# Attention with windows and global tokens, then a gated feed-forward part: the prologue in another order

## The chip, the cores and the metric

One Trainium2 chip; the program runs on 8 cores, each on its own half of one of four sequences, with nothing exchanged between them. The metric is the device time in microseconds of the slowest core, as a median over runs.

## The reference

`x` is 4 x 2048 tokens of 256 features in float32, with 16 heads of 16.

```python
loc = einsum('bnihd,bnjhd->bnihj', qw, kw) * scale        # windows of 128 tokens, 16 per sequence
scores = zeros(...); scores[window n, window n] = loc     # all other scores are 0, not minus infinity
gi = arange(0, S, S // 64)                                # 64 global tokens, one in 32
scores[gi, :, gi] += gq . gk * scale
attn = softmax(scores over all 2048 keys)
x = layernorm(x + (attn @ v) @ wo.T + bo)
xr, xk = mixes of x and x shifted by one token
x = layernorm(x + sigmoid(xr @ W_r.T) * (relu(xk @ W_k.T)**2 @ W_v.T))
```

A query so has three parts in its softmax: its own window, the tokens outside it (each with a score of 0, so their values enter as one plain sum), and, for the four global tokens of a window, a correction on the 64 global keys.

## The kernel before, in words

Each core holds 1024 tokens of its own: 8 windows in 4 chunks (`x_sb`, two windows each). It also needs from the other half of its sequence the sum of all tokens (`xoT` gives it, 1024 KB into `xo_sb`, a part of `x1T`), the global tokens (`xg_sb`) and, for the shift by one token, the last token of that half, worked out in full (the halo, functions with `halo` and `h_` in their names). The engines run hand-written queues in program order and meet at semaphores; no scheduler moves anything.

Prologue. Weights and tokens are split into a high and a low part (`WH`, `WL`, `xh`, `xl`), and `unit(U)` on PE (L484) makes queries (U even) or keys (U odd) of chunk U // 2 in twelve matmuls. ACT (`first_part`, `second_part`), DVE (`rest_of`, L1149) and DVE or POOL (`third_part`) cut the result into three bf16 parts, and SP copies the parts in six DMAs a unit into stacks (`load_stack`, L376), from which one matmul a head gives the scores at float32 accuracy. `v_unit(w)` makes the values of a window; DVE or ACT copies them to `va_all`.

The global tokens run beside it: queries and keys (`global_projections`, L530), masked keys `k_diag`, scores in bank S, then `gs1`, `gs2`, their maximum `g_neg` (`g_max`), exponentials, the difference `gc`, transposes (`global_transposed`), the product with the global values `gv` (`global_numerators`), and the result `g_out`. Both `g_neg` and `g_out` reach `cor`, one row in 32 of 128 partitions, by way of `cor_dram`. The sums of each window (`sums_of`), of the other half (ACT, L953) and their differences give `xrest`; its product with `W["v"]` (`v_rest`, L586) gives the values outside each window, `vr_sb`, which go to `vrest_dram` and from there to all partitions of `vrest` (`load_vrest`, L395).

Steps. Step s takes scores and maxima of window s (`scores`, `maximum`, L1174; bank S has two halves, so a matmul group waits for the maximum two before it), the transposed scores, exponentials and the product with the values of window s - 1, and attention, output product, sum and layer norm of window s - 2 (`attention`, `first_sum`, L1337), with the feed-forward part behind. The maxima go over POOL (`m_parts`), a transpose and ACT (`mT`) into the stack, by a DMA (`load_maxima`). POOL's `others(t)` (L1563) multiplies `vrest` and `cor` into `t_rest` and `t_cor` and adds them to `other`, which `attention(t)` needs; its first one waits for `vrest_in[0]` and `cor_in`. POOL's `x_and_bias(w)` (L1593) makes `x_bo`, which `first_sum(w)` needs. `first_sum(0)` writes the first y; DVE's maxima of window 3 are queued behind it, its statistics and `halo_sum`. Steps from 3 on are not touched by the change.

SP is one queue: what waits on it holds up every transfer behind it. ACT issues one DMA of its own (L901).

## Time and profile before

| what | us |
| --- | --- |
| median of 3 runs (lowest, highest) | 124.92 (124.41, 125.48) |
| the profiled execution, its own time | 124.83 |
| its span on the slowest core (core 3) | 123.1 |
| PE, DVE busy | 106.1 (86%), 95.6 (78%) |
| POOL, ACT busy | 71.2 (58%), 68.4 (56%) |

The span runs from the first to the last instruction of a core; the time of the execution also has what lies around it, here 1.7 us. A busy share is a mean over stages with different limits, so it names no bound by itself: a stage is read from the wait that ends last in it.

### The profile page before, as it was taken

The numbers are of one execution on the slowest core, as the hardware profiler recorded it, in microseconds if no ns is written. First come the engines' busy times: TensorE is split into PE (matmuls) and PEld (weight loads), VectorE is DVE, ScalarE is ACT, GpSimd is POOL, SyncE is SP. The second block draws the span as 40 slices with busy tenths as digits, with TensorE's granted clock in tenths as the row PEclk, the third lists the DMA queues.
The fourth block names the chain that finished last, engine by engine and source line by source line (L and its number), as shares of the span: only waits on it lengthen the run. The fifth ranks groups of instructions, "written<-read, shape, count | busy, mean of one in ns | idle before, by whom it ended". The sixth has DMA issues, their size and how long they took to land.

```text
span 123.1 us, 2952 instructions; the slowest of 8 cores (119.7 to 123.1 us)
## 1 busy us (share of the span) xinstructions
PE 106.1 (86%) x1004; PEld 83.6 (68%) x1004; DVE 95.6 (78%) x212; ACT 68.4 (56%) x165; POOL 71.2 (58%) x165
## 2 busy tenths in 40 slices
PE   6979969799968896999589999999999997997920
PEld 4669936789636795677469687786786766785700
DVE  5386899976597968596998979498895579787981
ACT  4047857972039454669237458576487691735530
POOL 7910639121202459747757674589788697753581
PEclk9999999999999999999976999999999999999996
DMA  2989699875525594475474300410000101010113
GB/s 11 265 239 307 173 224 224 177 199 156 162 41 173 114 321 184 111 213 151 139 205 132 94 0 0 128 51 3 3 5 3 43 3 43 5 43 0 45 48 122
DMA packets 11841, 14.03 MB, mean 114 GB/s; under 512 B 2057, under 2 KB 9650, under 8 KB 11826
## 3 DMA queue, kind: packets, MB, share of 16 engines
q1 hardware_dynamic: 11682, 13.58, 40.4%
q10 hardware_dynamic: 144, 0.26, 0.6%
q8 instruction: 8, 0.13, 0.5%
q14 instruction: 7, 0.06, 0.2%
HBM read 6.33 MB, written 1.09 MB: 60 GB/s over the span
## 4 chain that ended last, share of the span: by engine, by line
DVE 31%; PE 30%; DMA 15%; issue 7%; POOL 6%; ACT 5%; SPq 3%; POOLq 1%; DVEq 0%
DMA w_v<-wv 7%; DVE smax L1176 6%; DMA vrest<-vrest_dram 5%; PE A L456 5%; PE B L456 4%; DMA cor_dram<-g_out 3%; PE V L680 3%; PE S L651 3%; DVE rest L1306 3%; DVE rest L1155 3%; PE C L467 2%; PE C L456 2%; PE T L456 2%; DVE num L1328 2%; PE T L668 2%
## 5 line engine op out<-in xcount | busy, mean ns | idle before, releaser
L1176 DVE TENSOR_REDUCE smax<-S 128x4 f32<-128x512 f32 x32 | 20.9, 685 | 4.8 <-PE S L651 4.3
L980 ACT ACTIVATE pT<-T 128x512 f32<-128x512 f32 x32 | 17.7, 589 | 4.1 <-PE T L668 4.0
L680 PE MATMUL V<-pT,va_all 128*32 128x128 f32 x256 | 10.7, 279 | 0.0
L1551 POOL TENSOR_TENSOR rs<-ve,minus_half 128x1 f32<-128x1 f32 x16 | 9.2, 574 | 1.3
L1096 ACT ACTIVATE av<-V 128x512 f32<-128x512 f32 x8 | 4.8, 597 | 9.1 <-PE V L680 9.1
L1541 POOL TENSOR_TENSOR ve<-mv,eps 128x1 f32<-128x1 f32 x16 | 3.7, 233 | 9.6 <-DVE mv L1348 7.7
L456 PE MATMUL B<-w_o,attT 128*128 128x256 f32 x32 | 8.8, 399 | 0.3
L1612 POOL CAST m_parts<-negm 128x16 bf16<-128x16 f32 x8 | 1.8, 221 | 12.2 <-DVE negm L1392 12.0
L456 PE MATMUL A<-rest,w_k 128*128 128x256 f32 (+1 forms) x40 | 8.1, 345 | 0.7 <-DVE rest L1306 0.7
L680 PEld LDWEIGHTS V<-pT,va_all 128*32 128x32 f32 x256 | 6.2, 109 | 3.6 <-issue 2.5
L456 PEld LDWEIGHTS A<-rest,w_k 128*128 128x128 f32 x40 | 6.4, 190 | 2.1 <-DVE rest L1306 1.5
L1575 POOL TENSOR_TENSOR t_rest<-vrest,e_zero 128x272 f32<-128x272 f32 x8 | 5.6, 701 | 2.8 <-DMA vrest<-vrest_dram 2.8
L1008 ACT ACTIVATE rest<-A 128x512 f32<-128x512 f32 (+1 forms) x5 | 2.6, 512 | 8.3 <-PE A L456 8.3
L456 PEld LDWEIGHTS B<-w_o,attT 128*128 128x128 f32 x32 | 5.4, 189 | 2.5 <-issue 2.1
L1597 POOL TENSOR_TENSOR x_bo<-xt_sb,bo_row 128x256 f32<-128x256 f32 x8 | 6.0, 750 | 1.9 <-DMA xt_sb<-x_tok 1.9
L1581 POOL TENSOR_TENSOR other<-t_rest,t_cor 128x272 f32<-128x272 f32 x8 | 6.3, 788 | 0.6
L1342 DVE TENSOR_TENSOR y<-B,x_bo 128x256 f32<-128x256 f32 x8 | 3.3, 416 | 4.3 <-PE B L456 4.3
L1306 DVE SCALAR_TENSOR_TENSOR rest<-step_x,mu,x1T 128x256 f32<-128x256 f32 (+1 forms) x10 | 6.2, 655 | 0.6 <-POOL step_x L1630 0.3
L668 PE MATMUL T<-stack0q,stack0k 98*128 98x128 bf16 x64 | 5.5, 220 | 1.2 <-ACT pT L980 0.7
L651 PE MATMUL S<-stack0k,stack0q 96*128 96x128 bf16 x64 | 5.6, 220 | 0.8 <-DVE smax L1176 0.8
L1027 ACT ACTIVATE x_sb<-y,shift,rs 128x256 f32<-128x256 f32 x6 | 3.6, 597 | 4.4 <-POOL shift L1555 4.4
L927 ACT ACTIVATE parts<-rest 128x512 bf16<-128x512 f32 x8 | 4.9, 626 | 1.9 <-DVE rest L1155 1.9
(249 smaller groups left out, 321.0 us busy)
## 6 DMA issues: line engine op xcount, KB each, us to landing
stack0q<-parts SPq DMA_DIRECT2D x12, 128.0 KB, 4.3
stack0k<-parts SPq DMA_DIRECT2D x12, 128.0 KB, 4.5
x1T<-xoT SPq DMA_DIRECT2D x1, 1024.0 KB, 10.1
xt_sb<-x_tok SPq DMA_DIRECT2D x2, 512.0 KB, 4.6
out<-parts SPq DMA_DIRECT2D x8, 128.0 KB, 1.7
vrest<-vrest_dram SPq DMA_DIRECT2D x1, 816.0 KB, 6.5
x_sb<-xT SPq DMA_DIRECT2D x3, 256.0 KB, 10.5
stack1q<-parts SPq DMA_DIRECT2D x6, 128.0 KB, 2.4
```

The source lines that it names most:

```text
L456: last = mm(dst, lhs(kc), rhs(kc), start=(kc == 0), stop=(kc == KC - 1))
L651: last = mm(S[:, g % 2, WIN * i:WIN * (i + 1)], q[0:SROWS, h, tok], k[0:SROWS, h, tok], start=True, stop=True)
L668: last = mm(T[:, g % 2, WIN * i:WIN * (i + 1)], k[0:TROWS, h, tok], q[0:TROWS, h, tok], start=True, stop=True)
L680: last = mm(V[32 * i:32 * (i + 1), WIN * g:WIN * (g + 1)], va_all[:, w, VW * h:VW * h + 32], pT[:, w % 2, h, :], start=True, stop=True)
L927: fn(parts[:, p, slot(kind, 1), :], rest[:, p, :], ACT.Identity).then_inc(part2, 1)
L980: fn(pT[:, t % 2, GH * n:GH * (n + 1), :], T[:, n % 2, :].rearrange("p (h q) -> p h q", h=GH), ACT.Exp, scale=SCALE).then_inc(exp_done, 1)
L1176: v.tensor_reduce(smax[:, w % 2, GH * n:GH * (n + 1)], S[:, n % 2, :].rearrange("p (h k) -> p h k", h=GH), AX.X, ALU.max, negate=True).the ...
L1306: last = v.scalar_tensor_tensor(mixed[:, kc, 0:WIN * n], step_x[:, kc, 0:WIN * n], mu[:, which, kc:kc + 1], x1T[:, kc, WIN * first:WIN * ( ...
L1551: scale = g_.tensor_tensor(rs[:, p, :], ve[:, p, :], minus_half[:, :], ALU.pow)
L1575: chain.link(g_.tensor_tensor(t_rest[:, :].rearrange(h3, h=HEADS), vrest[:, t, :].rearrange(h3, h=HEADS), ez, ALU.mult))
L1581: g_.tensor_tensor(other[:, p, :], t_rest[:, :], t_cor[:, :], ALU.add).then_inc(other_done, 1)
L1597: g_.tensor_tensor(x_bo[:, w % 2, :], xt_sb[:, w % XW, :], bo_row[:, :], ALU.add).then_inc(x_bo_done, 1)
```

## The change

The queries of the global tokens move ahead of unit 0 on PE, and the halo's own query is made with them (33 columns, `gq` column 0); the keys move between units 0 and 1. `xg_sb` is fetched from ACT's queue and is a wider tile: its last columns are `xrest`, so one product of 73 rows gives the global values and the values outside each window, and one copy brings both to `gv`. The value units use banks V, B, A, C (then B, V), and ACT copies six of the eight. Of `xoT` only the last 128 columns come early; the other 896 and the last chunk of x are issued behind stack0. `g_neg` and `g_out` go straight from SBUF to `cor`; the own global tokens are ordered so that this is one pattern, and `same` is a copy of `hmask`. DVE gives two passes over the global scores and `h_qd` to POOL. In step 0 and 1 PE, ACT, DVE and POOL run in another order. In the diff, lines of "..." stand for what is left out; eight blanks of indentation are taken off.

```diff
+xg_sb = sb("xg_sb", [128, KC, VROW + NW + 1])
...
+gq = sb("gq", [128, KC, 1 + GOWN])
...
+gv = sb("gv", [GLOB + NW + 1, HEADS, VW])
...
+xrest = xg_sb[:, :, VROW:VROW + NW + 1]
+vr_sb = gv[GLOB:GLOB + NW + 1].rearrange("p h d -> p (h d)")
...
-    return proj_bank(w) if w < NW - 2 else C
+    return (V, B, A, C, B, V, C, C)[w]
+def max_bank(w):
+    return S[:, 0] if w else T[:, 1]
...
-    sp.dma_start(xg_sb[:, :, :], xgT).then_inc(g_in, 16)
     sp.dma_start(W["v"][:, :, :], wv).then_inc(wv_in, 16)
     sp.dma_start(bv_col[:, :], bv).then_inc(bv_in, 16)
-    sp.dma_start(xo_sb, xoT).then_inc(xo_in, 16)
-    for c in range(2, NCH):
-        sp.dma_start(x_sb[:, c, :, :], xT[c]).then_inc(x_in[c], 16)
+    sp.dma_start(xo_sb[:, :, TOK - WIN:TOK], xoT[:, :, TOK - WIN:TOK]).then_inc(xo_halo_in, 16)
+    sp.dma_start(x_sb[:, 2, :, :], xT[2]).then_inc(x_in[2], 16)
...
+    sp.dma_start(x_sb[:, 3, :, :], xT[3]).then_inc(x_in[3], 16)
+    sp.dma_start(xo_sb[:, :, 0:TOK - WIN], xoT[:, :, 0:TOK - WIN]).then_inc(xo_in, 16)
+    sp.wait_ge(g_max, 1)
+    sp.wait_ge(cor_zero, 1)
+    for g in range(KC):
+        sp.dma_start(cor[0:WIN:GAP, :, NV + HB * g:NV + HB * (g + 1)], g_neg[GOWN * g:GOWN * (g + 1), :]
+                     ).then_inc(neg_in, 16)
     sp.dma_start(W["o"][:, :, :], wo).then_inc(wo_in, 16)
...
-        sp.dma_start(cor_dram[:, NV + HB * g:NV + HB * (g + 1)], g_neg[GOWN * g:GOWN * (g + 1), :]).then_inc(neg_out, 16)
     load_stack(2)
-    sp.wait_ge(neg_out, 16 * KC)
-    sp.wait_ge(cor_zero, 1)
-    sp.dma_start(cor[0:WIN:GAP, :, NV:COR], cor_dram[:, NV:COR].rearrange("(w r) f -> r w f", r=GPW)
-                 ).then_inc(neg_in, 16)
+    load_maxima(0)
+    sp.dma_start(xt_sb[:, :, :], x_tok[:, 0:XW, :]).then_inc(xt_in[0], 16)
     load_stack(3)
-    load_maxima(0)
...
-    sp.wait_ge(g_row, 1)
-    sp.dma_start(cor_dram[:, 0:NV], g_out[:, :]).then_inc(cor_out, 16)
     sp.wait_ge(vr_done, 2)
     sp.dma_start(vrest_dram, vr_sb[1:NW + 1, :]).then_inc(vr_out, 16)
-    sp.dma_start(xt_sb[:, :, :], x_tok[:, 0:XW, :]).then_inc(xt_in[0], 16)
-    sp.wait_ge(cor_out, 16)
-    sp.dma_start(cor[0:WIN:GAP, :, 0:NV], cor_dram[:, 0:NV].rearrange("(w r) f -> r w f", r=GPW)
-                 ).then_inc(cor_in, 16)
+    load_maxima(1)
     sp.wait_ge(vr_out, 16)
     load_vrest(0)
-    load_maxima(1)
+    sp.wait_ge(g_row, 1)
+    sp.dma_start(cor[0:WIN:GAP, :, 0:NV], g_out[:, :]).then_inc(cor_in, 16)
     load_vrest(1)
...
+    def global_queries():
...
+        n = 1 + GOWN
...
+            last = project(T[:, 0, n * g:n * (g + 1)], lambda kc: W["q"][:, kc, 128 * g:128 * (g + 1)],
+                           lambda kc: xg_sb[:, kc, 0:n])
+        last.then_inc(g_proj, 1)
...
-        pe.wait_ge(g_v, 1)
+        pe.wait_ge(vr_done, 1)
+        pe.wait_ge(h_T, 2)
...
+    def halo_keys():
+        pe.wait_ge(xo_halo_in, 16)
+        pe.wait_ge(g_qk, 4)
...
+            last = project(T[:, 1, WIN * g:WIN * (g + 1)], lambda kc: W["k"][:, kc, cols],
+                           lambda kc: xo_sb[:, kc, halo])
...
+        pe.wait_ge(va_done, 6)
...
+        project(V[0:GLOB + NW + 1, 0:HID], lambda kc: xg_sb[:, kc, 1:VROW + NW + 1], lambda kc: W["v"][:, kc, :]
+                ).then_inc(vr_proj, 1)
...
+        pe.wait_ge(mT_sb, 1)
...
+        pe.wait_ge(va_done, 5)
+        pe.wait_ge(h_diag, 1)
...
+        if w == 0 and g == 1:
             pe.wait_ge(bias_done, 1)
...
+    global_queries()
     unit(0)
+    global_keys()
     unit(1)
-    global_projections()
     unit(2)
+    global_scores()
     unit(3)
-    global_scores()
     v_unit(0)
     v_unit(1)
-    pe.wait_ge(wv_in, 16)
-    project(V[0:GLOB, 0:HID], lambda kc: xg_sb[:, kc, :], lambda kc: W["v"][:, kc, :]).then_inc(g_vp, 1)
     v_unit(2)
     v_unit(3)
-    halo_qk()
+    halo_keys()
     halo_v()
     scores(0, 0)
     scores(0, 1)
-    global_transposed()
     unit(4)
     scores(0, 2)
-    global_numerators()
     scores(0, 3)
+    unit(5)
+    v_unit(4)
+    global_transposed()
+    scores(1, 0)
+    max_transposed(0)
+    scores(1, 1)
+    v_unit(5)
+    halo_scores()
+    scores(1, 2)
     value_bias()
+    scores(1, 3)
     v_rest()
-    max_transposed(0)
-    unit(5)
-    scores(1, 0)
-    scores(1, 1)
-    scores(1, 2)
-    scores(1, 3)
-    halo_scores()
     scores_T(0, 0)
     scores_T(0, 1)
+    halo_transposed()
     scores_T(0, 2)
+    max_transposed(1)
+    global_numerators()
     scores_T(0, 3)
-    max_transposed(1)
-    v_unit(4)
-    times_v(0, 0)
-    times_v(0, 1)
-    v_unit(5)
-    times_v(0, 2)
-    times_v(0, 3)
+    for g in range(NG):
+        times_v(0, g)
     for s in range(2, NW + 1):
         t, o, l = s - 1, s - 2, s - 3
         ffn = [w for w in range(NW) if FFN_STEP[w] == s]
         if s < NW:
             scores(s, 0)
             scores(s, 1)
...
+    act.dma_start(xg_sb[:, :, 0:1 + GLOB], xgT).then_inc(g_in, 16)
...
-    high_x(1)
     act.wait_ge(b_in, 16)
-    first_part(0)
-    high_w("v")
-    first_part(1)
-    second_part(0)
-    second_part(1)
...
+        fn(gq[:, g, :], T[:, 0, (1 + GOWN) * g:(1 + GOWN) * (g + 1)], ACT.Identity, bias=b_col[:, 0, g:g + 1]
            ).then_inc(g_qk, 1)
+    first_part(0)
+    high_x(1)
+    act.wait_ge(g_proj, 2)
     for g in range(KC):
...
+        fn(gk[:, g, :], T[:, 1, GLOB * g:GLOB * (g + 1)], ACT.Identity, bias=b_col[:, 1, g:g + 1]).then_inc(g_qk, 1)
+    second_part(0)
+    first_part(1)
+    high_w("v")
+    second_part(1)
     first_part(2)
     first_part(3)
     second_part(2)
+    act.wait_ge(dve_const, 1)
+    value_copy(0)
+    value_copy(1)
     second_part(3)
     high_x(2)
...
+    value_copy(2)
+    value_copy(3)
+    act.wait_ge(g_arg1, 1)
+    fn(gs1, gs1, ACT.Exp, scale=SCALE)
+    act.wait_ge(h_proj, 1)
...
+    act.wait_ge(g_arg2, 1)
+    fn(gs2, gs2, ACT.Exp, scale=SCALE).then_inc(g_exp, 1)
+    high_x(3)
+    first_part(4)
...
+    act.wait_ge(xo_halo_in, 16)
...
+    value_copy(4)
...
+    rest_of(0)
     low_x(1)
-    sums_of(0)
-    rest_of(0)
-    rest_of(1)
-    third_part(0)
-    third_part(1)
...
+    dve.wait_ge(g_qk, 3)
     v.tensor_tensor(k_diag[:, 0, :, :], gk[:, 0, :].unsqueeze(1).broadcast_to([128, HB, GLOB]),
                     hmask[:, :].unsqueeze(2).broadcast_to([128, HB, GLOB]), ALU.mult).then_inc(g_diag[0], 1)
+    third_part(0)
+    rest_of(1)
+    third_part(1)
     rest_of(2)
-    sums_of(1)
     rest_of(3)
-    v_out(0)
...
-    v_out(1)
     dve.wait_ge(g_max, 1)
-    v.tensor_tensor(gs2, gs2, neg, ALU.add).then_inc(g_arg2, 1)
...
-    dve.wait_ge(dve_const, 4)
-    v.tensor_copy(gv[:, :, 0:HEAD], V[0:GLOB, 0:HID].rearrange("p (h d) -> p h d", h=HEADS)).then_inc(g_v, 1)
-    sums_of(2)
-    dve.wait_ge(g_exp, 1)
-    v.tensor_tensor(gc, gs2, gs1, ALU.subtract).then_inc(g_cor, 1)
-    sums_of(3)
+    sums_of(0)
     maximum(0, 0)
-    dve.wait_ge(xo_in, 16)
...
+    sums_of(1)
+    def rest_sums():
+        sums_of(2)
+        maximum(1, 0)
+        sums_of(3)
+        maximum(1, 1)
+        halo_maxima()
+        dve.wait_ge(xo_halo_in, 16)
...
+        v.tensor_tensor(xrest, xbat[:, :].unsqueeze(2).broadcast_to([128, KC, NW + 1]), xwin[:, :, :],
+                        ALU.subtract).then_inc(xrest_done, 1)
...
+        v.tensor_copy(gv[:, :, 0:HEAD], V[0:GLOB + NW + 1, 0:HID].rearrange("p (h d) -> p h d", h=HEADS)
...
+                if s == 1 and n == 2:
+                    dve.wait_ge(bias_mm, 1)
+                    dve.wait_ge(row_in, 16 * N_ROW)
+                    v.tensor_tensor(bo_row[:, :], T[:, 1, 0:HID], bo_row[:, :], ALU.add).then_inc(bias_done, 1)
+                    halo_probabilities()
             if s == 0:
-                dve.wait_ge(neg_in, 16)
+                dve.wait_ge(neg_in, 16 * KC)
             dve.wait_ge(smax_done, NG * (s + 1))
...
         if s == 0:
+            rest_sums()
+        if s == 1:
+            v_rest()
+            rest_of(4)
             dve.wait_ge(g_num, 1)
             v.tensor_copy(g_out[:, :], B[0:GOWN, 0:NV]).then_inc(g_row, 1)
-            v_rest()
-            dve.wait_ge(bias_mm, 1)
...
-            rest_of(4)
             rest_of(5)
-            halo_maxima()
-            v_out(4)
-            halo_probabilities()
-            v_out(5)
...
+    for g in range(KC):
+        last = g_.tensor_tensor(h_qd[:, g, g:HEADS:KC], hmask[:, :], gq[:, g, 0:1].broadcast_to([128, HB]), ALU.mult)
+    last.then_inc(h_diag, 1)
...
+    pool.wait_ge(g_max, 1)
+    neg = g_neg[:, :].unsqueeze(2).broadcast_to([2 * GOWN, HB, GLOB])
+    g_.tensor_tensor(gs2, gs2, neg, ALU.add).then_inc(g_arg2, 1)
+    pool.wait_ge(g_exp, 1)
+    g_.tensor_tensor(gc, gs2, gs1, ALU.subtract).then_inc(g_cor, 1)
...
-        if s == 1:
+        if s == 2:
+            third_part(4)
+        if 0 <= t and s <= 4:
+            others(t)
+        if s == 2:
             pool.wait_ge(bias_done, 1)
             x_and_bias(0)
             g_.tensor_tensor(h_x[:, :], h_x[:, :], bo_row[0:1, :], ALU.add).then_inc(h_xbo_done, 1)
-        if 0 <= t and s <= 4:
-            others(t)
-        if s == 1:
-            third_part(4)
         if 0 <= o and s <= 4:
```

PE at the head of its queue, before (T<-xg_sb,w_q are the global queries, A and B<-xh,wh_q are unit 0, C<-xh,wh_k is unit 1):

```order
L782 MATMUL V<-m_parts 128x256 x25
L480 MATMUL A<-xh,wh_q 128x256 [waits wh_done_q,xh_done]
L480 MATMUL A<-xh,wh_q 128x256
...
L467 MATMUL C<-xh,wl_k 128x256 x2
L456 MATMUL T<-xg_sb,w_q 128x32 [waits wq_in,g_in]
L456 MATMUL T<-xg_sb,w_q 128x32 x3
L456 MATMUL T<-xg_sb,w_k 128x64 [waits wk_in]
L456 MATMUL T<-xg_sb,w_k 128x64 x3
L467 MATMUL A<-xh,wh_q 128x256 [waits rest_done,wh_done_q,xh_done]
```

and now:

```order
L795 MATMUL V<-m_parts 128x256 x25
L453 MATMUL T<-xg_sb,w_q 128x33 [waits wq_in,g_in]
L453 MATMUL T<-xg_sb,w_q 128x33 x3
L477 MATMUL A<-xh,wh_q 128x256 [waits wh_done_q,xh_done]
L477 MATMUL A<-xh,wh_q 128x256
...
L477 MATMUL B<-xl,wh_q 128x256 x2
L453 MATMUL T<-xg_sb,w_k 128x64 [waits wk_in]
L453 MATMUL T<-xg_sb,w_k 128x64 x3
L464 MATMUL C<-xh,wh_k 128x256 [waits wh_done_k,xh_done]
```

The queries have moved from behind unit 1 to the very front, with their wait for `g_in`; the keys stand between units 0 and 1.

DVE around the copies of the values outside the windows, before (vr_sb and vrh_sb are the copies, smax<-S a window maximum, bo_row the output bias):

```order
L1236 TENSOR_TENSOR xrest<-xbat,xwin 128x18 [waits dve_seq]
L1176 TENSOR_REDUCE smax<-S 128x4 [waits s_mm] x2
L1392 TENSOR_TENSOR negm<-smax,cor 128x16 [waits smax_done,neg_in]
L1396 COPY g_out<-B 32x272 [waits g_num]
L1241 COPY vr_sb<-V 9x16x16 [waits vr_proj]
L1243 COPY vrh_sb<-V 1x256
L1400 TENSOR_TENSOR bo_row<-T,bo_row 128x256 [waits row_in,bias_mm]
L1176 TENSOR_REDUCE smax<-S 128x4 [waits s_mm] x2
```

and now (the copies are gv<-V and vrh_sb<-V, h_den to h_p the halo's probabilities):

```order
L1246 TENSOR_TENSOR xg_sb<-xbat,xwin 128x2x9 [waits dve_seq]
L1189 TENSOR_REDUCE smax<-S 128x4 [waits s_mm]
L1400 TENSOR_TENSOR bo_row<-T,bo_row 128x256 [waits row_in,bias_mm]
L1265 SCALAR_TENSOR_TENSOR h_den<-h_p,h_sum 16x1 [waits h_exp]
L1268 RECIPROCAL h_rden<-h_den 16x1 [waits dve_seq]
L1270 TENSOR_SCALAR h_p<-h_p,h_rden 16x129 [waits dve_seq]
L1189 TENSOR_REDUCE smax<-S 128x4 [waits s_mm]
L1406 TENSOR_TENSOR negm<-smax,cor 128x16 [waits smax_done]
L1252 COPY gv<-V 73x16x16 [waits dve_const,vr_proj]
L1254 COPY vrh_sb<-V 1x256
```

The copies stood ahead of the maxima of window 1; now they stand behind all four, the bias and the halo's probabilities.

POOL from the row of others of window 0 on, before (t_rest, t_cor and other are that row, parts<-rest a third part, m_parts to m_diff the maxima of a window, x_bo input and bias of window 0):

```order
L1597 TENSOR_TENSOR x_bo<-xt_sb,bo_row 128x256 [waits xt_in0,bias_done]
L1646 TENSOR_TENSOR h_x<-h_x,bo_row 1x256
L1575 TENSOR_TENSOR t_rest<-vrest,e_zero 128x272 [waits cor_in,vrest_in0,e_done]
L1577 TENSOR_TENSOR t_cor<-cor,e_cor 128x272
L1581 TENSOR_TENSOR other<-t_rest,t_cor 128x272 [waits pool_seq]
L1515 TENSOR_TENSOR parts<-rest,parts 128x512 [waits part2]
L1612 CAST m_parts<-negm 128x16 [waits mT_mm,e_done,negm_done]
L1614 TENSOR_TENSOR m_parts<-negm,m_parts 128x16 [waits pool_seq]
L1617 TENSOR_TENSOR m_used<-m_parts 128x16 [waits m_parts_done]
L1619 TENSOR_TENSOR m_diff<-m_used,cor 128x16 [waits pool_seq]
L1575 TENSOR_TENSOR t_rest<-vrest,e_zero 128x272 [waits e_done]
L1577 TENSOR_TENSOR t_cor<-cor,e_cor 128x272
```

and now:

```order
L1580 TENSOR_TENSOR t_rest<-vrest,e_zero 128x272 [waits cor_in,vrest_in0,e_done]
L1582 TENSOR_TENSOR t_cor<-cor,e_cor 128x272
...
L1617 CAST m_parts<-negm 128x16 [waits mT_mm,e_done,negm_done]
L1619 TENSOR_TENSOR m_parts<-negm,m_parts 128x16 [waits pool_seq]
L1622 TENSOR_TENSOR m_used<-m_parts 128x16 [waits m_parts_done]
L1624 TENSOR_TENSOR m_diff<-m_used,cor 128x16 [waits pool_seq]
L1507 TENSOR_TENSOR parts<-rest,parts 128x512 [waits part2]
L1580 TENSOR_TENSOR t_rest<-vrest,e_zero 128x272 [waits e_done]
L1582 TENSOR_TENSOR t_cor<-cor,e_cor 128x272
L1586 TENSOR_TENSOR other<-t_rest,t_cor 128x272 [waits pool_seq]
L1602 TENSOR_TENSOR x_bo<-xt_sb,bo_row 128x256 [waits xt_in0,bias_done]
L1655 TENSOR_TENSOR h_x<-h_x,bo_row 1x256
```

`x_bo` and `h_x` stood ahead of the first row of others; now they stand behind the second.

## Rows read from the trace of the kernel before

**Rows 1.** The page, part 4: the chain that ended last, by engine.

```profile
DVE 31%; PE 30%; DMA 15%; issue 7%; POOL 6%; ACT 5%; SPq 3%; POOLq 1%; DVEq 0%
```

**Rows 2.** The cores: us from the first to the last instruction, mean granted TensorE clock.

```profile
core 3: 123.1 us, clock 0.979
...
core 5: 121.5 us, clock 0.969
```

**Rows 3.** Timeline, core 3, PE and DVE: start us, us, engine, line, operation, out<-in, xcount, [idle before].

```profile
7.07 0.50 PE L480 MATMUL A<-xh,wh_q 128*128 128x256 f32 x2 [0.95 <-ACT xh L907]
...
10.43 1.08 PE L456 MATMUL T<-xg_sb,w_q 128*128 128x32 f32 x8
11.35 1.08 PE L456 MATMUL T<-xg_sb,w_k 128*128 128x64 f32 x8
...
25.80 0.61 PE L651 MATMUL S<-stack0k,stack0q 96*128 96x128 bf16 x8
...
50.58 0.42 DVE L1342 TENSOR_TENSOR y<-B,x_bo 128x256 f32<-128x256 f32 x1 [1.08 <-PE B L456]
...
52.30 2.64 DVE L1176 TENSOR_REDUCE smax<-S 128x4 f32<-128x512 f32 x4 [0.30 <-PE S L651]
```

**Rows 4.** Timeline, core 5: PE, POOL and DVE at the same places.

```profile
24.41 0.61 PE L651 MATMUL S<-stack0k,stack0q 96*128 96x128 bf16 x8
...
39.62 0.65 POOL L1575 TENSOR_TENSOR t_rest<-vrest,e_zero 128x272 f32<-128x272 f32 x1 [0.32 <-DMA vrest<-vrest_dram]
...
47.72 0.42 DVE L1342 TENSOR_TENSOR y<-B,x_bo 128x256 f32<-128x256 f32 x1 [0.71 <-PE B L456]
...
49.44 2.64 DVE L1176 TENSOR_REDUCE smax<-S 128x4 f32<-128x512 f32 x4 [0.31 <-PE S L651]
```

**Rows 5.** Timeline, core 3, POOL in step 2.

```profile
44.29 0.65 POOL L1575 TENSOR_TENSOR t_rest<-vrest,e_zero 128x272 f32<-128x272 f32 x1 [2.83 <-DMA vrest<-vrest_dram]
...
46.34 1.16 POOL L1515 TENSOR_TENSOR parts<-rest,parts 128x512 bf16<-128x512 f32 x1
47.45 0.39 POOL L1612 CAST m_parts<-negm 128x16 bf16<-128x16 f32 x1
```

**Rows 6.** Timeline, core 5: the DMA queues of ACT and SP.

```profile
0.81 0.40 ACTq L901 DMA_DIRECT2D x_sb<-xT  x1
...
32.50 0.91 SPq L420 DMA_DIRECT2D vrest_dram<-vr_sb  x1
33.45 0.40 SPq L421 DMA_DIRECT2D xt_sb<-x_tok  x1
...
34.89 0.46 SPq L398 DMA_DIRECT2D vrest<-vrest_dram  x1
```

**Rows 7.** DMA issues, core 3: KB each, median us from issue to landing.

```profile
x1T<-xoT SPq DMA_DIRECT2D x1, 1024.0 KB, 10.1
...
stack1k<-parts SPq DMA_DIRECT2D x6, 128.0 KB, 2.4
...
vrest<-vrest_dram SPq DMA_DIRECT2D x1, 272.0 KB, 6.5
...
xg_sb<-xgT SPq DMA_DIRECT2D x1, 64.0 KB, 7.7
```

**Rows 8.** DMA issues, core 5.

```profile
xg_sb<-xgT SPq DMA_DIRECT2D x1, 64.0 KB, 5.6
```

**Rows 9.** Tile stack0k, core 3, 10 to 30 us: its six DMAs.

```profile
DMA to landing us min/median/max: 5.8/5.9/6.3
```

**Rows 10.** Groups, core 3, 0 to 40 us: busy us, mean ns of one | idle before.

```profile
L1155 DVE SCALAR_TENSOR_TENSOR rest<-C,b_col,parts 128x256 f32<-128x256 f32 x6 | 2.6, 474 | 0.6 <-ACT parts L921 0.6
...
L1195 DVE TENSOR_TENSOR pT<-gk,hmask 128x512 f32<-128x512 f32 x1 | 1.5, 1531 | 0.0
...
L1212 DVE TENSOR_SCALAR g_neg<-g_neg 64x8 f32<-64x8 f32 x1 | 1.0, 1018 | 0.0
...
L1207 DVE SCALAR_TENSOR_TENSOR pT<-same,S 64x512 f32<-64x512 f32 x1 | 0.7, 669 | 0.0
```

196 lines of the change are left out of this document (75 added, 121 removed).

## The prediction

> **What bounds the kernel now.** I read the views in this order: the page, the spans of the cores, the timeline of the first 60 us by engine on two cores, the grouped instructions, the DMA issues. The chain that ended last changes hands all the way, DVE 31%, PE 30%, DMA 15% [rows 1]: no engine alone sets the end, so I look for the place where each window's step is handed on. Core 3 is the slowest with 123.1 us, core 5 takes 121.5 us [rows 2]. The program runs steps of 8 to 12 us from the window maxima on; from step 3 on its code is untouched. So the question is when step 3's first window maximum starts on DVE, and what happens before. On core 3 it is 52.30, on core 5 49.44 [rows 3, 4]. Ahead of that lie: first scores (25.80 and 24.41), y of window 0 (50.58 and 47.72) [rows 3, 4]. In between, POOL's row of the other windows (`t_rest`) starts at 44.29 on core 3, after 2.83 us of idle ended by the DMA of `vrest`; on core 5 at 39.62, after 0.32 us of such idle [rows 4, 5]. So the slowest core is late by transfers, and the others are held by DVE and PE in turns.
>
> **The change, part by part.** I place it on core 5, whose transfers are ordinary, and then ask what the slowest core does.
>
> *Head of PE.* PE now waits for `xg_sb` before unit 0. Its DMA is the second of ACT's queue, issued at about 1.2, behind one that is issued at 0.81 [rows 6]. On core 5 it took 5.6 us from issue to landing, on core 3 7.7 [rows 7, 8], from SP's queue with four ahead. I take 5.6, so 6.8, and bounds of 5.6 and 7.7: 6.8 to 8.9. Unit 0 began at 7.07 on core 3 [rows 3], so the wait itself costs about nothing at 6.8. The queries stood between units 1 and 2 and take 11.35-10.43 = 0.9 us, the keys as much; units 0 and 1 take 10.43-7.07 = 3.36, with some short waits in it, so I take 1.6 each [rows 3]. Queries, unit 0, keys, unit 1 are 5.0: unit 1 is done at 11.8.
>
> *Up to the first maxima.* DVE has the longer queue: after unit 0 two pieces of `rest` (0.47 each [rows 10]), `xl` (0.7), the first `k_diag` (1.53), a third part (0.7), two pieces of `rest` give 14.4; the third part of unit 1 must wait for ACT's second part (0.7 late) and ends at 15.8; four more pieces give 17.5 (the 0.7s are estimates from the pass over 512 columns in rows 10, 0.67). The global scores are three passes of 0.67 and one of 1.02, 3.0, then one of 0.67 and a sum over 512 columns that I put at the same [rows 10]: the first window maximum starts at 21.8. Before it waited for scores that began at 24.41 (core 5). Are the stacks there? Before, stack0's key pieces took 5.8 to 6.3 us to land [rows 9], behind `xoT` (1024 KB, 10.1 us [rows 7]). Now 896 of its 1024 columns and one `x_sb` chunk are issued behind stack0. With a free queue such a piece takes 2.4 us (stack1k) [rows 7]; SP's twelve issues end at about 18, so 20.4 against 20.8, when PE has done units 2 and 3, four value units and the halo products. The cover is thin: if they take 6.0 us, scores wait until 24.0 and this gain is gone. I take 2.4 to 3. The ten instructions taken off DVE's queue (four value copies, the `gv` copy of its own, two passes over `gs2` and `gc`, the two of `h_qd`, `h_sum`) go to ACT and POOL. They cost nothing there as long as those two are ahead of DVE at 24 to 26. The thin place is ACT's copy of the maxima, which stands behind the two `xo` sums: these want the late `xoT`, which I put at 23.9 (1.1 MB behind stack0, from 18.6 on at somewhat more than its rate of today, 1024 KB in 10.1 us), and ACT comes to them at 24.5. Cover 0.6 us; beyond that it costs one for one.
>
> *From there to the row of the rest.* Four maxima of 0.66 (2.64 for four [rows 3]) and a sum of 0.67 end at 25.1. PE's unit 5 (1.6), a value unit (0.8) and the transposes (0.6) stand behind the second maximum (23.1), so scores of window 1 come at 26.1. From here DVE runs four maxima (2.6), a sum (0.67), the halo's maximum (0.45), four small sums (1.1), the bias (0.4), the halo's probabilities (1.35), the minimum (0.15) and two copies (0.75), the small ones estimated at 0.15 to 0.4 each from the 0.42 of y's sum and the passes in rows 10: 7.4, so `vr_done` at 33.5. The copies stand behind all that, though PE has the product at 30.9: two maxima, bias and probabilities delay it by 2.6 us. On core 5 the write to DRAM was issued at 32.50 [rows 6], so this link does not gain, it loses 1.0.
>
> *Transfers to POOL.* The write and the broadcast: 34.89-32.50 = 2.4 us, then 39.62-34.89 = 4.7 on core 5 and 6.5 on core 3 [rows 4, 6, 7]. In this 4.7 the 512 KB of `xt_sb`, issued at 33.45, stood ahead [rows 6]; they are now issued before stack1k. The nearest without them is 2.4 (stack1k). I take 3.7, bounds 2.4 and 6.5. Sum: 33.5+2.4+3.7 = 39.6. The `g_out` copy is issued behind the broadcast, straight from SBUF, and I hold it hidden; if it lands later than `vrest` its delay counts fully.
> The Trainium skill, "DMA: Bandwidth & Descriptors", section on the anatomy of one DMA, puts about 2 us of fixed cost on each DMA. The write of 2.4 us here is near it. By that page the hop through DRAM that `g_out` loses is worth 2 us to it, which the sum does not need.
>
> *POOL in step 2.* This is the new order. Behind the row of others (2.0, from 44.29 to 46.34) come the four small ones of the maxima (1.1), the third part (1.1, 46.34 to 47.45 [rows 5]), the row of window 1 (2.0), and only then `x_bo` (0.7, an estimate from `t_rest`'s 0.65, which is as wide). y of window 0 needs it: 39.6+2.0+1.1+1.1+2.0+0.7 = 46.5. PE would have had the product at 45.5. DVE stands there, and the statistics, the halo's sum and window 3's maxima are queued behind it. The halo's sum waits for POOL's next (0.7) and takes 0.4: window 3's maxima at 47.7 (0.1 for the handing over), against 49.44: 1.7 us gained on core 5.
>
> *The slowest core.* Core 3 was 2.9 us later than core 5. If half of its late landings come back (half of 2.1 at the head, half of 2.8 at `vrest`), its maxima are at 47.7+1.05+1.4 = 50.15, against 52.30: 2.15 gained. Its end is then 123.1-2.15 = 120.95 and core 5's 121.5-1.7 = 119.8 [rows 2]. The profiled execution took 124.83 around a span of 123.1, 1.7 more; so 122.7. The median of the runs is 124.92, 0.1 above the profiled one, which I leave out. I forecast 122.7 us, 1.8% less.
>
> **The rivals.**
> *The wait at PE's head decides (slower).* Everything in the sum hangs on the landing of `xg_sb`, one for one. For it: `xg_sb` used to have units 0 and 1 as cover, its rows now land in a wider tile in runs of 260 bytes, and the first DMA on that queue is ahead. Against: all other early transfers had 3 to 7 us, and this one has fewer ahead. The gain of 2.15 is gone when it lands 2.15 after 6.8, at 9.0; a loss over 1% needs 10.2, near where it lands today on core 3 (2.7+7.7). With 10.3: 122.7+3.5 = 126.2.
> The Trainium skill, "DMA: Bandwidth & Descriptors", section Specifications, has it that transfers under 512 bytes do a read-modify-write and miss the line rate. No row of the kernel before has 260-byte runs; by that rule this rival gains weight.
> *The rest's chain is no earlier (same).* `vr_done` is not earlier than today, and the way from there is a transfer of 3.9 to 6.5 us plus a longer list on POOL. With core 3's 6.5: 33.5+2.4+6.5 = 42.4, y 6.9 later at 49.3, maxima at 50.5, plus half the head (1.05) 51.55: 0.75 gained, 124.1; with 0.7 more for a late `g_out` 124.8. For it: the 2.83 us idle in rows 5. Against: `xt_sb` is out of the way.
> *The whole head start is kept (much faster).* First scores come 3.6 us earlier on core 5. If the broadcast takes 2.4, y comes at 45.2 and the maxima at 46.4, on core 3 with half the head at 47.5: nearly 5 gained there, of which I count 4, since another core then ends last: 120.8. For it: stack1k's 2.4 is the only landing here with a free queue. Against: stack1k's own last pieces are still ahead of the write.
>
> **How the numbers follow.** The forecast 0.50, the rest's chain 0.25, the head start kept 0.12, the wait at the head 0.13. The range goes from 120.7 (the fast case) to 125.4, short of the worst landing. A measurement here tells about 1%, 1.2 us. Faster by over 1% (below 123.7): most of the forecast 0.42, the fast case 0.12, a little of the second 0.03: 0.57. Within 1%: 0.08 of the forecast, 0.20 of the second: 0.28. Slower: 0.15.
>
> **What would show it.** Right: `xg_sb` lands by 7.5 and the queries start then; the first maximum at 21 to 23; scores of window 2 at 36 to 38 with POOL's `t_rest` only at 39 to 41; DVE idle before y of window 0, ended by POOL's `x_bo`; window 3's maxima at 47.5 to 50.5. Wrong: a hole of over 2 us on PE before the queries; first scores idle on a DMA of stack0; `t_rest` not the last thing that DVE waits for in step 2; `g_out` landing after `vrest`; a tail from step 3 on that differs by more than 1 us from 70.8 (123.1-52.3).

## The result, and where the time went

The changed kernel takes 128.87 us (128.31 to 129.97, 5 runs) against 125.48 (124.41 to 126.28, 5 runs) of the kernel before beside it: a ratio of 1.035 (95% interval 1.029 to 1.042). Slower, where 1.8% faster was forecast, and outside the range. Each time below is a median over all executions of a run; a ratio leaves out executions in which a die ran slow as a whole and is not given where too few are left, and the mean spans leave out cores whose granted clock was under 0.87.

The page of the changed kernel, part 4, the chain that ended last, by engine and then by line:

```profile
PE 37%; DVE 27%; DMA 12%; issue 9%; ACT 5%; SPq 4%; POOL 3%; POOLq 0%; ACTq 0%; DVEq 0%
DVE smax L1189 7%; DMA x1T<-xoT 6%; PE A L453 6%; DMA xg_sb<-xgT 6%; PE V L691 4%; SPq L373 4%; DVE rest L1315 3%; PE S L661 3%; PE T L679 3%; PE B L453 3%; PE C L453 3%; PE A L464 2%; DVE num L1337 2%; PE C L464 2%; PE B L770 2%
```

For the kernel before, whose chain by engine is [rows 1], the chain by line was:

```profile
DMA w_v<-wv 7%; DVE smax L1176 6%; DMA vrest<-vrest_dram 5%; PE A L456 5%; PE B L456 4%; DMA cor_dram<-g_out 3%; PE V L680 3%; PE S L651 3%; DVE rest L1306 3%; DVE rest L1155 3%; PE C L467 2%; PE C L456 2%; PE T L456 2%; DVE num L1328 2%; PE T L668 2%
```

DMAs stood in the chain before too, with 15% in all against 12% now. New among the named ones are `xg_sb`, the wait put at the head, and `xoT`, the transfer put behind stack0, with 6% each. The spans of the cores have drawn apart; cores 3 and 5 had 123.1 and 121.5 in [rows 2].

```profile
core 0: 119.7 us, clock 0.957
core 1: 125.3 us, clock 0.942
core 2: 125.1 us, clock 0.937
core 3: 122.2 us, clock 0.933
core 4: 120.3 us, clock 0.944
core 5: 127.1 us, clock 0.897
core 6: 124.9 us, clock 0.948
core 7: 121.5 us, clock 0.969
```

Cores 7 and 5, one early and the slowest. The timeline of the changed kernel on core 7 (PE, POOL and DVE), to hold against [rows 3 to 5]:

```profile
6.18 1.08 PE L453 MATMUL T<-xg_sb,w_q 128*128 128x33 f32 x8 [0.23 <-DMA xg_sb<-xgT]
10.91 0.40 PE L464 MATMUL A<-xh,wh_q 128*128 128x256 f32 x2
21.93 1.27 DVE L1189 TENSOR_REDUCE smax<-S 128x4 f32<-128x512 f32 x2
33.02 0.42 DVE L1254 COPY vrh_sb<-V 1x256 f32<-1x256 f32 x1
40.47 0.65 POOL L1580 TENSOR_TENSOR t_rest<-vrest,e_zero 128x272 f32<-128x272 f32 x1 [7.06 <-DMA vrest<-vrest_dram]
48.19 0.42 DVE L1351 TENSOR_TENSOR y<-B,x_bo 128x256 f32<-128x256 f32 x1 [1.96 <-POOL x_bo L1602]
49.53 2.46 DVE L1189 TENSOR_REDUCE smax<-S 128x4 f32<-128x512 f32 x4
```

On core 5, an ordinary core of the kernel before, the first maximum and the last copy of the rest were here:

```profile
24.83 0.69 DVE L1176 TENSOR_REDUCE smax<-S 128x4 f32<-128x512 f32 x1 [0.70 <-PE S L651]
31.14 0.40 DVE L1243 COPY vrh_sb<-V 1x256 f32<-1x256 f32 x1
```

The changed kernel on core 5, with SP's issues between the same places:

```profile
8.36 1.61 PE L453 MATMUL T<-xg_sb,w_q 128*128 128x33 f32 x8 [2.17 <-DMA xg_sb<-xgT]
9.78 0.77 PE L477 MATMUL A<-xh,wh_q 128*128 128x256 f32 x2
16.23 0.40 PE L464 MATMUL A<-xh,wh_q 128*128 128x256 f32 x2
26.54 1.27 DVE L1189 TENSOR_REDUCE smax<-S 128x4 f32<-128x512 f32 x2
34.43 0.47 SPq L415 DMA_DIRECT2D xt_sb<-x_tok  x1
34.94 4.22 SPq L373 DMA_DIRECT2D stack1k<-parts  x6
38.18 0.42 DVE L1254 COPY vrh_sb<-V 1x256 f32<-1x256 f32 x1
39.21 0.60 SPq L419 DMA_DIRECT2D vrest_dram<-gv  x1
42.34 0.34 SPq L398 DMA_DIRECT2D vrest<-vrest_dram  x1
46.30 0.65 POOL L1580 TENSOR_TENSOR t_rest<-vrest,e_zero 128x272 f32<-128x272 f32 x1 [7.73 <-DMA cor<-g_out]
56.04 2.64 DVE L1189 TENSOR_REDUCE smax<-S 128x4 f32<-128x512 f32 x4 [0.31 <-PE S L661]
```

The granted clock of core 5 in stretches of PE (us, PE busy, PEclk, DMA share, GB/s); core 7 shows 1.00 in all three:

```profile
7.00:10.00 3.00, 1.64 (x9) 0.79 0.88 208
10.00:13.00 3.00, 3.00 (x15) 0.50 0.29 72
13.00:16.00 3.00, 3.00 (x18) 0.57 0.28 78
```

The reader is to see three things. First, the head: `xg_sb` is 2.2 us later on core 5 than on core 7, but unit 2 (A<-xh,wh_q, at 10.91 and 16.23) is 5.3 us later. After 2.17 us of idleness PE ran at 0.50, the 1.2 GHz level; the 4.7 us from the queries to unit 2 became 7.9. Second, the middle: from the first maximum to the last copy of the rest it is 11.1 and 11.6 us (6.3 before, as a mean over the cores), then 7.5 and 8.1 to `t_rest`, and POOL has stood idle for over 7 us when that comes. In all, even core 7, with the head start kept in full, reaches window 3's maxima at 49.53, where core 5 was at 49.44 before. Third, the end: window 3's maxima come 9.1 to 9.7 us behind `t_rest`, on every core. The rest of the program is as before: 70.6 us as a mean over the cores from there to the end, 71.1 before.

A table over all kernels helps to keep these apart. Worked out from the timelines of each kernel's profiled execution, as a mean over its eight cores: start of unit 0, of DVE's first window maximum, of the last copy of the rest (vrh_sb), of `t_rest`, of window 3's maxima (M3, with the latest core), and from there to the end. The last column is the mean span of the cores over all executions of the run, less that of the kernel before run on the same chip. The slowest of eight cores scatters from run to run; this mean repeats within 0.3 us for the kernel before on three of four chips (121.6 to 121.9), the fourth had 122.4. The other columns come from one execution each, so a difference of some tenths in them says nothing.

| kernel | unit 0 | 1st max | copies | t_rest | M3 (latest) | to the end | mean span |
| --- | --- | --- | --- | --- | --- | --- | --- |
| before | 6.6 | 25.3 | 31.6 | 40.8 | 50.3 (52.3) | 71.1 | 0 |
| changed | 8.6 | 24.0 | 35.3 | 43.4 | 52.6 (56.0) | 70.6 | |
| c0, the changed one again | 8.6 | 24.0 | 36.2 | 45.3 | 54.9 (57.2) | 71.1 | +2.6 |
| e1 unit 0 first | 6.1 | 21.5 | 34.1 | 43.4 | 52.4 (56.0) | 71.1 | +1.8 |
| e2 warm-up 44 | 9.3 | 24.1 | 36.2 | 46.4 | 55.6 (58.3) | 70.8 | +3.6 |
| e3 x_bo first | 8.7 | 24.1 | 35.4 | 44.6 | 52.9 (56.9) | 71.1 | +1.8 |
| e4 xg narrow | 8.2 | 23.4 | 35.5 | 44.7 | 54.1 (57.9) | 70.8 | +2.1 |
| e5 e1, xt_sb late | 6.4 | 21.9 | 34.1 | 42.0 | 51.2 (56.2) | 71.1 | +1.1 |
| e6 e1, bulk early | 6.4 | 25.0 | 38.2 | 46.6 | 55.8 (58.9) | 70.3 | +4.8 |
| e7 e6, xt_sb late | 6.5 | 24.2 | 37.2 | 44.1 | 53.3 (57.8) | 71.4 | +4.6 |
| e8 e5, chain early | 6.5 | 21.7 | 30.4 | 39.6 | 49.2 (52.8) | 72.6 | -0.3 |
| e9 before, copies late | 7.1 | 26.0 | 36.0 | 44.2 | 53.9 (57.8) | 70.6 | +1.9 |
| e10 before, queries first | 7.9 | 26.3 | 32.8 | 43.2 | 52.8 (55.6) | 71.5 | +1.2 |
| e11 before, bulk late | 7.0 | 24.8 | 34.0 | 43.3 | 53.4 (57.7) | 70.9 | +2.3 |
| e14 chain early alone | 8.9 | 24.5 | 32.8 | 43.5 | 53.7 (57.9) | 71.3 | +3.3 |
| e16 e14, xt_sb late | 8.4 | 23.6 | 31.8 | 40.2 | 49.9 (54.9) | 72.7 | +1.4 |
| e17 before, xt_sb early | 6.7 | 25.1 | 31.4 | 41.1 | 52.0 (54.0) | 70.7 | +1.3 |
| e15 e8, w_v later | 6.4 | 21.7 | 30.5 | 39.7 | 48.9 (50.8) | 71.5 | -1.7 |
| e12 e15, x_bo earlier | 6.4 | 21.8 | 30.6 | 38.5 | 47.3 (49.0) | 71.1 | -2.1 |
| e13 e12, split | 6.5 | 21.9 | 31.1 | 38.7 | 50.3 (55.0) | 71.1 | -0.1 |

### The profile page after: what moved, and what is told of

Same layout as the page of the kernel before. It is cut to its first block, busy times and chain, and to the rows that moved or that the text cites. A ratio compares the mean times of both kernels' runs of the same rounds, so it can differ in the third digit from the quotient of the medians.

```text
span 127.1 us, 2920 instructions; the slowest of 8 cores (119.7 to 127.1 us)
## 1 busy us (share of the span) xinstructions
PE 111.3 (88%) x992; PEld 89.9 (71%) x992; DVE 92.8 (73%) x202; ACT 68.4 (54%) x168; POOL 73.5 (58%) x163
## 4 chain that ended last, share of the span: by engine, by line
PE 37%; DVE 27%; DMA 12%; issue 9%; ACT 5%; SPq 4%; POOL 3%; POOLq 0%; ACTq 0%; DVEq 0%
DVE smax L1189 7%; DMA x1T<-xoT 6%; PE A L453 6%; DMA xg_sb<-xgT 6%; PE V L691 4%; SPq L373 4%; DVE rest L1315 3%; PE S L661 3%; PE T L679 3%; PE B L453 3%; PE C L453 3%; PE A L464 2%; DVE num L1337 2%; PE C L464 2%; PE B L770 2%
## 5 line engine op out<-in xcount | busy, mean ns | idle before, releaser
L691 PE MATMUL V<-pT,va_all 128*32 128x128 f32 x256 | 11.8, 305 | 0.0
L1580 POOL TENSOR_TENSOR t_rest<-vrest,e_zero 128x272 f32<-128x272 f32 x8 | 6.1, 756 | 7.7 <-DMA cor<-g_out 7.7
L691 PEld LDWEIGHTS V<-pT,va_all 128*32 128x32 f32 x256 | 7.1, 119 | 3.8 <-issue 2.9
L1170 DVE SCALAR_TENSOR_TENSOR rest<-A,b_col,parts 128x256 f32<-128x256 f32 x7 | 3.1, 479 | 5.6 <-ACT parts L931 5.6
L1315 DVE SCALAR_TENSOR_TENSOR rest<-step_x,mu,x1T 128x256 f32<-128x256 f32 (+1 forms) x10 | 6.7, 711 | 0.6 <-POOL step_x L1635 0.3
L679 PE MATMUL T<-stack0q,stack0k 98*128 98x128 bf16 x64 | 6.5, 247 | 0.6 <-ACT pT L996 0.5
L1521 POOL TENSOR_TENSOR pT<-gk,hmask 128x512 f32<-128x512 f32 x1 | 1.0, 1046 | 9.6 <-ACT gk L955 9.6
L1337 DVE TENSOR_TENSOR num<-B,other 128x272 f32<-128x272 f32 x8 | 3.5, 435 | 4.0 <-POOL other L1586 2.3
L931 ACT ACTIVATE parts<-A,b_col 128x256 bf16<-128x256 f32 x7 | 3.0, 467 | 6.3 <-PE A L464 4.2
```

Of the source, the lines that this page charges most:

```text
L679: last = mm(T[:, g % 2, WIN * i:WIN * (i + 1)], k[0:TROWS, h, tok], q[0:TROWS, h, tok], start=True, stop=True)
L691: last = mm(V[32 * i:32 * (i + 1), WIN * g:WIN * (g + 1)], va_all[:, w, VW * h:VW * h + 32], pT[:, w % 2, h, :], start=True, stop=True)
L1315: last = v.scalar_tensor_tensor(mixed[:, kc, 0:WIN * n], step_x[:, kc, 0:WIN * n], mu[:, which, kc:kc + 1], x1T[:, kc, WIN * first:WIN * ( ...
L1337: chain.link(v.tensor_tensor(num[:, :, :], B[:, :].rearrange("p (h d) -> p h d", h=HEADS)[:, :, 0:VW], other[:, w % 2, :].rearrange("p (h ...
L1580: chain.link(g_.tensor_tensor(t_rest[:, :].rearrange(h3, h=HEADS), vrest[:, t, :].rearrange(h3, h=HEADS), ez, ALU.mult))
```

## The experiments

**At the head: e1, e2, e4.** The first theory was that the wait for `xg_sb` and the clock behind it are the whole loss.

```diff
-            global_queries()
             unit(0)
+            global_queries()
```

> Edit: on PE unit 0 stands ahead of the queries of the global tokens again (ACT copies its first part ahead of gq); all else as in the changed kernel. Theory A (the loss is at the head: xg_sb lands at 8.4 to 8.8 us on three or four cores, PE idles about 2 us and then runs at 1.2 GHz for 4 us): unit 0 starts at 5.2 to 7.5 on every core, no core shows a granted clock under 0.9 from 7 to 13 us, window 3's maxima start at 49.5 to 51.5 on all cores instead of up to 56.0, and the time falls by 3 to 5 us, to 124 to 126. Theory B (the loss is made in step 2, by the chain of the rest and POOL's list, and the head only moves it): window 3's maxima stay at 54 or later on the slowest core, and the time stays within 1 us of 128.9.

Measured: 128.99 us, ratio 1.036 (1.025 to 1.048). Every first maximum came by 22.3 us, up to 5.8 us sooner than in the changed kernel, and window 3's maxima came at 48.1 to 56.0, against 49.5 to 56.0 there. The head is a cost, but what it gave back was lost further on. Theory A fell as the whole story. What is late next, e1's timeline on core 0 (ACT and DVE) shows:

```profile
26.61 1.06 ACT L987 ACTIVATE xr<-x1T 128x1024 f32<-128x1024 f32 x1 [2.02 <-DMA x1T<-xoT]
26.37 0.18 DVE L1406 TENSOR_TENSOR negm<-smax,cor 128x16 f32<-128x16 f32 x1 [1.40 <-DMA cor<-g_neg]
34.05 1.08 ACT L996 ACTIVATE pT<-T 128x512 f32<-128x512 f32 x2 [2.47 <-PE T L679]
```

ACT waits for the 896 late columns of `xoT`, DVE for the global maxima in `cor`: transfers that on the late cores of the changed kernel were partly hidden by the cores' own lateness (there ACT waited 0.7 to 1.7 us for `xoT` on four cores, and DVE nowhere for `cor`).

```diff
-WARM = 26
+WARM = 44
```

> Edit: the warm-up products at PE's head (they compute nothing that is used) are 44 instead of 26, so PE is busy to about 8.4 us instead of 6.0; every core gets some 2.3 us more of useless work at the head. Theory A1 (the wait for xg_sb costs one for one and then again through the clock, which falls to 1.2 GHz after 2 us of idleness): the cores with a late xg_sb start the queries at 8.5 to 9 as now but at the full clock, and reach unit 2 about 2 us earlier (14.5 instead of 16.4); the other cores lose about 2 us; the slowest core ends 1.5 to 2.5 us earlier: 126.5 to 127.5. Theory A2 (only the wait counts, not the clock): 128.5 to 129.5, no change. Theory B (the head does not matter): no change as well, but with the late cores' first maxima where they are, at 26.5.

Measured: 130.43 us, ratio 1.046 (1.030 to 1.061). No core falls below 1.00 between 7 and 16 us, and from unit 0 to the first maximum it is 14.8 us on all cores, against 16.0 to 16.8 on cores 1, 5 and 6 of the changed kernel (14.8 on its others). So the clock's part is real, 1.2 to 1.9 us from unit 0 on. It was bought with idle work that all eight cores paid, and the time rose: A1 had the mechanism and not the balance.

```diff
-            act.dma_start(xg_sb[:, :, 0:1 + GLOB], xgT).then_inc(g_in, 16)
+            act.dma_start(xg_in[:, :, :], xgT).then_inc(g_in, 16)
...
             sp.dma_start(xo_sb[:, :, 0:TOK - WIN], xoT[:, :, 0:TOK - WIN]).then_inc(xo_in, 16)
+            sp.dma_start(xg_sb[:, :, 0:1 + GLOB], xgT).then_inc(g_in2, 16)
```

> Edit: xg_sb is fetched into a tile of its own of 65 columns, 520 contiguous bytes in a partition, for queries and keys; a second fetch of it, behind xoT on SP, fills the wide tile for the product of 73 rows (64 KB more in all). Theory C (the runs of 260 bytes make the landing slow): the landing after issue falls from 4.9 to 7.5 us to 4 to 5.5, the late cores lose their wait, and the time falls by 2 to 4 us, to 125 to 127. Theory D (the landing is set by what all queues move in the first 8 us, as x_sb of the same queue is late on the same cores): the landings stay at 4.9 to 7.5 with the late ones on the cores whose x_sb is late, and the time stays within 1 us of 128.9.

Measured: 128.98 us, ratio 1.025 (1.016 to 1.033), landings of 4.8 to 6.9 us (4.9 to 7.5 in the changed kernel), late on the cores whose `x_sb` came late. Theory D. The rule of the Trainium skill, "DMA: Bandwidth & Descriptors", section Specifications, is that transfers under 512 bytes are slower; with runs of 260 and of 520 bytes the landings differ by less than the cores do, so these runs neither bear it out nor refute it at this size.

**POOL's list: e3.** On POOL, with the wait for `bias_done` and the sum for `h_x` moved too:

```diff
+                if s == 1:
+                    x_and_bias(0)
                 if 0 <= t and s <= 4:
                     others(t)
-                if s == 2:
-                    x_and_bias(0)
```

> Edit: on POOL the wait for the bias, x_bo of window 0 and h_x stand ahead of the first row of others again, in the 7 us in which POOL waits for vrest and cor. Theory A (x_bo ends last: DVE waited 1.96 us for it ahead of y of window 0, while PE's product was there at 46.5 on core 0): y of window 0 starts 1.3 to 1.9 us earlier after t_rest (5.9 to 6.4 instead of 7.7), window 3's maxima as much, and the time falls by 1.3 to 1.9 us, to 127.0 to 127.6. Theory B (another wait is as late: PE's product at a low clock, or the halo's product of one row): under 0.7 us, 128.2 to 129.

Measured: 129.22 us, ratio 1.030 (1.006 to 1.055). Both theories held, each on its cores: M3 came 7.3 to 7.8 us behind `t_rest` on four cores and 8.9 to 9.5 on the other four, where PE showed 0.50 to 0.78 in the stretch from 50 us on (core 5: 0.73 in the one before) and its product was as late as `x_bo`. DVE's wait on such a core (e3, core 4):

```profile
54.64 0.43 DVE L1351 TENSOR_TENSOR y<-B,x_bo 128x256 f32<-128x256 f32 x1 [1.45 <-PE B L453]
```

and PE's clock there, from the windows of the same core:

```profile
46.00:50.00 4.00, 0.56 (x7) 0.85 1.01 385
50.00:54.00 4.00, 3.82 (x27) 0.50 0.32 92
```

PE had waited for the rest, as everything had, and came back at half its clock.

**The transfers: c0, e5, e6, e7.** These ran on one chip, with the changed kernel among them.

> The changed kernel itself, as the measure for the others of this group on the same chip. Both theories: 128 to 130, with the queries at 6.2 to 8.8 us and window 3's maxima at 49.5 to 56.

Measured: 130.15 us. e5 is e1 with this:

```diff
             load_maxima(0)
-            sp.dma_start(xt_sb[:, :, :], x_tok[:, 0:XW, :]).then_inc(xt_in[0], 16)
             load_stack(3)
...
             sp.dma_start(cor[0:WIN:GAP, :, 0:NV], g_out[:, :]).then_inc(cor_in, 16)
+            sp.dma_start(xt_sb[:, :, :], x_tok[:, 0:XW, :]).then_inc(xt_in[0], 16)
```

> Edit: e1 (unit 0 first) and xt_sb (512 KB) fetched behind the first broadcast of the rest and g_out instead of ahead of stack1k. In e1 all cores had their first maxima by 22.3 us and still 48.1 to 56.0 at window 3's maxima: the rest's write took 2.4 us from issue to the next issue on two cores and 4.6 to 4.9 on the others, the broadcast 3.5 to 6.6. Theory E (those transfers stand behind 512 KB of xt_sb and the stack1k pieces in the DMA queues): the write falls to 2.4 to 3.2 us on all cores, t_rest starts 1 to 3 us earlier on the slow ones, and the time falls by 1.5 to 3 us, to 126 to 127.5. Theory F (the delay is made earlier, by xoT, x_sb chunk 3 and w_o behind stack0: ACT waits 2 us for xoT, DVE 1 to 2.5 us for the global maxima in cor): under 1 us gained, with xrest at 31.5 to 32.2 as in e1 on the slow cores.

Measured: 128.15 us. The way from the write's issue to the broadcast's fell from 3.9 us to 2.0 as a mean (2.4 at most), `t_rest` came 1.4 us earlier, the mean span fell by 0.6: theory E. F's part stayed, with xrest at 31.0 to 32.8 on five cores.

e6 is e1 with this (chunk 3 of x in the same way, behind chunk 2); e7 has `xt_sb` late besides, as e5.

```diff
             sp.dma_start(xo_sb[:, :, TOK - WIN:TOK], xoT[:, :, TOK - WIN:TOK]).then_inc(xo_halo_in, 16)
+            sp.dma_start(xo_sb[:, :, 0:TOK - WIN], xoT[:, :, 0:TOK - WIN]).then_inc(xo_in, 16)
...
             load_stack(1)
-            sp.dma_start(xo_sb[:, :, 0:TOK - WIN], xoT[:, :, 0:TOK - WIN]).then_inc(xo_in, 16)
```

> Edit: e1 (unit 0 first) and the other 896 columns of xoT and chunk 3 of x issued at the head again, as in the kernel before; xt_sb stays ahead of stack1k. Theory F (the transfers put behind stack0 collide there with stack1q, w_o, the global maxima and then the rest): stack0's pieces take 5 to 6 us again and first scores start at 23.5 to 25 instead of 20, but ACT no longer waits for xoT nor DVE for cor, xrest comes at 28.5 to 30 on all cores, the spread of window 3's maxima shrinks to 3 us, and the time falls by 2 to 4 us, to 125 to 127. Theory E: the rest's write and broadcast still take 4.5 and 6 us, and the time stays within 1 us of e1.

> Edit: both of the last two, with unit 0 first: the DMA queues as in the kernel before except that xt_sb is behind the first broadcast. If the loss is the transfers' alone (E and F together), this is as fast as the kernel before or faster by up to 1.5 us: a ratio of 0.985 to 1.00. If a part of it is in the engines' order (the copies of the values outside the windows behind all four maxima, x_bo behind two rows of others), the ratio stays at 1.01 to 1.02.

Measured: 132.43 and 131.75 us, 3 to 3.5 us of mean span worse than e1 and e5. Both of my theories missed. The table says why: with first scores back at 23 to 25 us the copies of the rest come at 37 to 38, 13 us behind the first maximum. My reading is that the changed order of the engines hangs the rest on the first maximum, so it can only do with early scores: the new order needs the late bulk, and the late bulk costs the rest. That is argued from the table; no run takes the two apart.

**The chain of the rest: e8, e14, e16.** In e8, on top of e5 (each engine's calls in short; ACT's copy of window 5's values moves with its product, and the waits on bank B with the numerators):

```diff
 PE    unit(5), v_unit(4)
+PE    v_unit(5)
 PE    scores(1, 0), max_transposed(0), scores(1, 1)
+PE    v_rest()
 PE    halo_scores(), scores(1, 2), value_bias(), scores(1, 3)
-PE    v_rest()
+PE    global_numerators()
 DVE   sums_of(2)
-DVE   maximum(1, 0), sums_of(3), maximum(1, 1), halo_maxima(), xrest
+DVE   sums_of(3), xrest, maximum(1, 0), maximum(1, 1), v_rest(), halo_maxima()
 SP    write of the rest
-SP    load_maxima(1)
 SP    broadcast, g_out
+SP    load_maxima(1)
```

> Edit: on top of e5 (unit 0 first, xt_sb behind the first broadcast) the chain of the rest goes ahead of window 1's work again: DVE makes xrest ahead of the maxima of window 1, PE its product ahead of scores (1,2), DVE the two copies behind the second maximum of window 1, PE the global numerators ahead of the transposed scores, SP the write ahead of window 1's maxima. Two figures are used: the time, and the mean of the eight cores' spans over the runs (121.9 for the kernel before, 124.3 for the changed one, 123.1 for e5). Theory G (the change puts the rest's copies 11 us behind the first maximum, 6.3 before, so everything in step 2 waits for t_rest, and each late landing shows one for one): vr_done comes 2.5 to 3.5 us earlier than in e5, at 30 to 32, t_rest 2 to 3 us earlier, the mean span falls by 2 to 3, to 120 to 121, and the time to 124 to 126. Theory H (the chain's place does not matter, the transfers are slow whenever they come): mean span within 0.7 of 123.1.

Measured: 126.53 us, ratio 1.009 (0.999 to 1.019), mean span 1.4 below e5 and 0.3 below the kernel before. Copies 3.7 us earlier, `t_rest` 2.4: theory G by its mechanism, with a mean span 1.4 us lower where it asked for 2 to 3, and a time half a us above its range.

e14 is the changed kernel with the lines of e8 and nothing else.

> Edit on the changed kernel: only the chain of the rest early, as in e8; the queries stay ahead of unit 0 and xt_sb ahead of the last pieces of stack1k. Theory G (the chain's place is the largest part of the loss): vr_done at about 30.5 on cores with an early xg_sb and 34.5 on the late ones (33.5 and 38 in the changed kernel), mean span 1.5 to 2.5 below the changed kernel's 124.3, so 122 to 122.8, and the time 126 to 127.5. Theory A (the head is the largest part): mean span 123.3 to 124.3, time 128 or more.

Measured: 131.43 us, ratio 1.054 (1.040 to 1.068). Nothing came back, which G excludes, and its mean span of 124.9 is above the 124.3 that A allows. The copies were 2.5 to 3.4 us earlier than in the changed kernel's two profiles, and `t_rest` as in the first of them (43.5 and 43.4; 45.3 in the second, on e14's chip). SP's queue on core 1 of e14 shows it:

```profile
33.80 0.47 SPq L416 DMA_DIRECT2D xt_sb<-x_tok  x1
36.66 0.65 SPq L421 DMA_DIRECT2D vrest_dram<-gv  x1
40.20 0.34 SPq L398 DMA_DIRECT2D vrest<-vrest_dram  x1
```

`vr_done` was there at 34.5. SP came to the write 2.2 us later, the write took 3.5 behind 512 KB of `xt_sb` and stack1k, and `t_rest` started at 46.97. e16 is e14 with the lines of e5 as well:

> Edit on e14: xt_sb behind the first broadcast and g_out. Theory P (xt_sb ahead of the rest's write undoes the early chain: in e14 from vr_done to t_rest 9.1 to 12.9 us, in e8 5.8 to 11.6 with 4.6 of the 8 cores under 8.2): vr_done to t_rest falls to 7 to 10 us, mean span 122.5 to 123.3. Theory A (the queries ahead of unit 0 undo it): mean span 124 to 125, with vr_done at 34 on the cores with a late xg_sb.

Measured: 128.59 us, ratio 1.022 (1.003 to 1.042), mean span +1.4 where e14 had +3.3: theory P, though on two chips. From `vr_done` to `t_rest` it was 6.7 to 9.5 us on seven cores and 11.0 on core 6. From e16 to e8 the head is the only difference in the code: 1.6 us.

**Parts alone, in the kernel before: e9, e10, e11, e17.** e9:

```diff
                     v.tensor_copy(g_out[:, :], B[0:GOWN, 0:NV]).then_inc(g_row, 1)
-                    v_rest()
...
                     maximum(1, 0)
                     maximum(1, 1)
+                    v_rest()
```

> Edit on the kernel before: only the two copies of the values outside the windows (vr_done) moved on DVE, from ahead of the bias to behind the second maximum of window 1, 3 us later. Theory G: t_rest moves by 3 us, from 39.3-44.3 to 42-47, uses up what slack there was (window 3's maxima came 8.0 us behind t_rest on the slowest core, 9 to 11 on the others), and the mean span rises by 1 to 2.5 from 121.9, the time by 1.5 to 3. Theory H: mean span within 0.5 of 121.9.

Measured: 129.84 us, ratio 1.028 (1.018 to 1.037), mean span +1.9. Theory G. In the profiled execution the first maxima were 0.7 us later than before, which the edit does not touch; from there to the copies it is 10.0 us instead of 6.3, and that is the edit.

e10, with `xg_sb` fetched on ACT's queue:

```diff
+            global_queries()
             unit(0)
             unit(1)
-            global_projections()
+            global_keys()
```

> Edit on the kernel before: only the global queries ahead of unit 0 on PE, with xg_sb on ACT's queue. Theory A (the head's wait and its clock): unit 0 starts 1 to 3.5 us later (7 to 10.5), on the cores with a late xg_sb at 1.2 GHz; first scores are 1 to 3 us later, mean span up by 1 to 2.5, time up by 2 to 3.5. Rival (units 0 and 1 have slack against DVE's queue before the first scores): mean span up by less than 0.7.

Measured: 128.89 us, ratio 1.025 (1.016 to 1.035), mean span +1.2. Theory A. On core 2 PE waited 1.56 us and then showed 0.74 and 0.69 in the stretches from 7 and from 10 us. The first maxima and the copies are 1.0 and 1.2 us later; `t_rest` is 2.4 later, and what the second half of that comes from was not found.

e11 (the last 128 columns stay at the head):

```diff
             load_stack(1)
+            sp.dma_start(x_sb[:, 3, :, :], xT[3]).then_inc(x_in[3], 16)
+            sp.dma_start(xo_sb[:, :, 0:TOK - WIN], xoT[:, :, 0:TOK - WIN]).then_inc(xo_in, 16)
```

> Edit on the kernel before: only chunk 3 of x and the 896 columns of xoT issued behind stack0, with ACT's two sums over xoT moved behind high_x(3). Theory F (the transfers put there reach ACT too late and crowd the rest's chain): stack0 lands in 2.5 us instead of 5 to 6, first scores 0.5 to 1.5 us earlier at most (DVE's own queue ends at 24), xrest 1 to 3 us later than the 26.1-28.3 of before, the mean span up by 0.5 to 2. Rival (the head start of stack0 is worth more): mean span down by 0.5 to 1.5.

Measured: 130.3 us, ratio 1.035 (1.018 to 1.051), mean span +2.3: theory F, above its range. First scores start at 24.4 on seven of eight cores with no wait for stack0: PE came to them from its own queue, in which it had waited 0.7 us for DVE's copies of the values (cores 0, 1 and 5). stack0's pieces landed in 2.8 to 4.2 us on cores 0, 1 and 2, above the 2.5 expected. On core 1 of e11, DVE waits for ACT's sum over `xoT`, and then for the product:

```profile
29.10 0.16 DVE L1237 TENSOR_TENSOR xbat<-xbat,xo_sum 128x2 f32<-128x2 f32 x1 [2.61 <-ACT xr L975]
35.47 0.41 DVE L1244 COPY vr_sb<-V 9x256 f32<-9x256 f32 x1 [2.31 <-PE V L458]
```

e17:

```diff
+            sp.dma_start(xt_sb[:, :, :], x_tok[:, 0:XW, :]).then_inc(xt_in[0], 16)
             load_stack(3)
...
             sp.dma_start(vrest_dram, vr_sb[1:NW + 1, :]).then_inc(vr_out, 16)
-            sp.dma_start(xt_sb[:, :, :], x_tok[:, 0:XW, :]).then_inc(xt_in[0], 16)
```

> Edit on the kernel before: only xt_sb (512 KB) issued ahead of unit 3's pieces of stack1k instead of behind the rest's write. Theory P: here stack1k is issued at 21 to 26 us and the write at 32 to 34, so xt_sb is past before the write, the broadcast has it no longer ahead: mean span 0 to 0.7 lower than 121.6 to 122.4. Rival (any 512 KB moved at 20 to 30 us delays stack1k, w_o and cor): mean span 0.5 to 1.5 higher.

Measured: 130.13 us, no ratio, mean span +1.3: the rival. `t_rest` came only 0.3 us later; the loss is in the scores. With 512 KB ahead of them stack1k and what is behind it come later: PE waits 0.3 to 2.5 us for window 0's maxima in the stack on seven cores (before 0.4 on one), and window 3's maxima come 10.8 us behind `t_rest` instead of 9.5. SP came to the broadcast up to 5.4 us behind the write, held by the DRAM write of `g_out`.

**Towards a faster one: e15, e12, e13.** Why did e8 need 72.6 us from M3 to the end? ACT and PE of e8, core 1:

```profile
48.29 0.63 ACT L1111 ACTIVATE w_v<-w_v 128x512 f32<-128x512 f32 x1 [5.51 <-DMA w_v<-wv]
49.54 1.08 PE L773 MATMUL B<-ident,av 128*128 128x128 f32 x4 [4.74 <-ACT av L1117]
```

ACT waits for the last weights ahead of the copy `av` that PE needs. In e15 the halving of `w_v` comes behind it, a step later:

```diff
-                if s == 2:
-                    act.wait_ge(ffn_in, 16 * N_FFN)
-                    fn(W["v2"][:, :, :], W["v2"][:, :, :], ACT.Copy, scale=0.5).then_inc(v2_half, 1)
...
                     fn(av[:, :], V[:, :], ACT.Copy).then_inc(av_sb, 1)
+                if s == 3:
+                    act.wait_ge(ffn_in, 16 * N_FFN)
+                    fn(W["v2"][:, :, :], W["v2"][:, :, :], ACT.Copy, scale=0.5).then_inc(v2_half, 1)
```

> Edit on e8: ACT halves the last weights (w_v, behind a wait for them) at the end of step 3 instead of step 2, where it stood ahead of the copy of the attention values. Theory I (in e8 the early cores give their head start back there: PE 4.7 us idle ahead of B<-av, 72.7 to 75.3 us from window 3's maxima to the end on four cores): the tail is 70 to 72 on all cores, the earliest cores end at 116 to 118 instead of 119 to 120, the mean span falls by 0.8 to 1.5 from 122.1; the time, set by the late cores, falls by less than 0.8. Theory J (they wait for something behind it as well): no change, within 0.4.

Measured: 125.15 us, ratio 1.004 (0.999 to 1.010); mean span 1.4 below e8, 1.7 below the kernel before. Theory I, with a time 1.4 us below e8's (another chip) where it allowed 0.8. In the kernel before PE waits 0.28 us at this place on every core, so the wait is one that only an earlier `t_rest` lays open.

e12:

```diff
                 if s == 2:
+                    x_and_bias(0)
                     third_part(4)
                 if 0 <= t and s <= 4:
                     others(t)
-                if s == 2:
-                    x_and_bias(0)
```

> Edit on e15: on POOL x_bo of window 0 and h_x stand ahead of the third part and the second row of others. Theory K (DVE waited 1.96 us for x_bo on nearly all cores in e8): window 3's maxima come 7.3 to 8 us behind t_rest instead of 9.05, mean span and time 0.8 to 1.6 below e15, which would be about 1 to 1.5% faster than the kernel before. Theory L (as in e3 PE's product is as late where its clock is low): 0 to 0.5.

Measured: 125.43 us, ratio 1.003 (0.997 to 1.009); mean span 0.4 below e15, M3 8.8 us behind `t_rest` instead of 9.2. Nearer to L: `x_bo` now waits for the late `xt_sb`, 1.02 us on core 3.

```profile
42.06 0.73 POOL L1605 TENSOR_TENSOR x_bo<-xt_sb,bo_row 128x256 f32<-128x256 f32 x1 [1.02 <-DMA xt_sb<-x_tok]
```

e13:

```diff
-            load_vrest(0)
+            load_vrest(0)    (window 0 alone)
             sp.wait_ge(g_row, 1)
             sp.dma_start(cor[0:WIN:GAP, :, 0:NV], g_out[:, :]).then_inc(cor_in, 16)
+            load_vrest(2)    (window 1)
```

> Edit on e12: the broadcast of the rest's windows 0 and 1 (272 KB) is split, window 0 first (136 KB), then g_out, then window 1. Theory M (the broadcast is late by its own size, 3.5 us at best): t_rest 0.5 to 1.5 us earlier on all cores, mean span and time 0.5 to 1 below e12. Theory N (it is late by what the other queues and cores move, up to 7.5 us from issue on the slow cores, whatever its size, and one DMA more costs 0.4 us of SP): within 0.4 of e12.

Measured: 126.49 us, ratio 1.016 (1.007 to 1.025), 1.9 us of mean span worse than e12. Both missed: `t_rest` did not move (38.7), and window 3's maxima fell from 8.8 to 11.6 us behind it. The maxima of window 1 go to the stack one DMA later: PE waited 0.9 to 3.6 us for them on six cores, where it had waited 0.3 and 0.7 on two in e12. What the rest of that loss is stays open.

So e12 has a mean core that is 2.1 us faster than before, and yet its ratio, which goes by the slowest of eight, does not differ from 1. Which transfers make one core late in one run and another in the next was not found.

## Why the prediction was wrong

Two steps failed. The term for the transfers to POOL was too small and its overlap wrong, so that the 1.7 us of gain forecast for an ordinary core did not come; and the slowest core was taken from the kernel before, with a head that costs it one for one. Forecast and measured on core 7 (early) and core 5 (the slowest): first maximum 21.8, against 21.9 and 26.5; start of the last copy of the rest 33.1, against 33.0 and 38.2; `t_rest` 39.6, against 40.5 and 46.3; y 46.5, against 48.2 and 54.3; window 3's maxima 47.7 on an ordinary and 50.15 on the slowest core, against 49.5 and 56.0.

*Up to the first maxima:* right where `xg_sb` came by 6.9. Unit 1 done at 11.8 was forecast, 10.9 to 11.7 measured on cores 0, 3, 4 and 7; first maximum 21.8, measured 21.9 to 22.7; stack0 in 2.4 to 2.7 us as taken.

*The copies of the rest:* forecast done at 33.5; on these cores the last of them starts at 33.0 to 33.8 and takes 0.4. That this link loses was in the sum. What it means was not: in the kernel before window 3's maxima came 8.0 us behind `t_rest` on core 3 and 9.0 to 10.9 on the others, which DVE and PE held. With `vr_done` later than before and everything else earlier, `t_rest` becomes the one wait of all cores, 9.1 to 9.7 us ahead of the maxima, and a late transfer ahead of it shows in full. e9, where this is done alone, costs 1.9 us.

*Transfers to POOL:* `t_rest` was put at 39.6 and came at 40.5 to 41.6 on the early cores. I credited the broadcast with `xt_sb` out of the way, 3.7 us, and it took that (3.5 to 3.7 on cores 5 and 7). But the write behind `xt_sb` and stack1k took 3.0 to 4.1 us to the broadcast's issue on the early cores, where 2.4 was taken from before, and `g_out`, held hidden in the sum, ended last on half of the cores. A transfer moved out of the way of one link stood in the way of the one ahead of it; in e1 that was 4.4 to 4.9 us on five cores. The 2.4 was also not what it was taken for. Before, SP did not wait for this write at all:

```profile
31.99 0.46 SPq L418 DMA_DIRECT2D cor_dram<-g_out  x1
34.26 0.59 SPq L423 DMA_DIRECT2D cor<-cor_dram  x1
```

Between them stand the write and `xt_sb` [rows 6]; SP waits 0.4 us for `g_out`'s write, issues the copy into `cor`, and the broadcast at 34.89 follows without a wait. So the 2.4 is mostly SP's own issuing. In e9 it is 1.4 on every core, again without a wait for the write, which so took 1.4 us at most. The Trainium skill, "DMA: Bandwidth & Descriptors", section "Anatomy of one DMA", gives a fixed cost of about 2 us, there for a DMA that GpSimd issues; the prediction set it beside its 2.4. The at most 1.4 us of e9, issued by SP, lie below it.

*POOL in step 2:* 6.9 us from `t_rest` to y, measured 7.7. The order was right; the second row of others takes 2.5 us instead of 2.0 and the third part 1.3 instead of 1.1. On core 3 of the kernel before, the one held by `t_rest`, it was 6.3 us: the longer list costs 1.4 wherever `t_rest` ends last. With `x_bo` first (e3) it is 5.7 to 6.0 on four cores, and the mean span is +1.8 where the changed kernel, on another chip, has +2.6.

*Thin cover:* ACT's copy behind the sums over `xoT` was given 0.6 us and called the thin place. `xoT` was put at 23.9 and came at 26.6 in e1 on core 0. The term was a size: 5.3 us for 1.1 MB, where the 896 KB alone took 7.9 there. In the changed kernel they took 5.0 on core 0 and 7.9 on core 5, and ACT waited 0.7 to 1.7 us on cores 2, 4, 5 and 6.

*The slowest core:* this step failed outright. I took core 3 for the slow one and gave it half of its late landings back. Another core is late in each run, three or four of eight, and the head makes them later: on core 5 the landing was 1.6 us behind the 6.8 that I took, and the first maximum 4.7 behind 21.8. "One for one" was the error: from the queries to the first maximum it is 15.7 us on core 7 and 18.2 on core 5, and the 2.4 between them is the clock's. The rival at the head asked for a landing at 10.2 for a loss of over 1%. In e10, where the head is changed alone, the queries started at 5.7 to 7.6 us and the loss was 2.5%. I weighed it by a landing with full clock behind it.

*The rivals* were not alternatives: each cost was there. The head (e10, +1.2), the rest's chain (e9, +1.9), the bulk behind stack0 (e11, +2.3) and xt_sb early (e17, +1.3) each cost time alone, 6.6 us together by their mean spans; the changed kernel has +2.6, so they overlap or the new order gains something; how much is which, no run shows. The second rival (the rest's chain no earlier) was the right mechanism for these; its price was worked out for a core with full clock at the head.

## What to carry to other kernels

Look for the wait that ends last on each core, not on the slowest alone: where a change makes one engine's work earlier and leaves a chain of transfers no earlier, that chain loses its slack, and the scatter of its transfers becomes the scatter of the time. A wait at the head of PE costs its length and can cost the clock behind it. Put parts of a change into the kernel before as well as taking them out of the changed one: here taking one part out (e1, e3, e14) gave back 0.8 us of mean span or nothing, and putting single parts in showed four that cost 1.2 to 2.3 us each. Before an interval between two issues is used as the time of a transfer, look at what the queue waited for in it.

## What the runs showed of the hardware

- After 1.93 to 2.82 us of idleness ahead of the queries PE ran at 1.2 GHz on cores 1, 5 and 6 of the changed kernel, for 3 to 6 us; after 0.97 and 1.16 us on cores 2 and 4 it did not. The length of the wait alone does not decide it: in e14 the clock fell after 1.18 us (core 3: 0.83, 0.60), in e10 after 1.25 (core 4), but not after 2.14 (core 6), and core 3 of e3 kept 1.00 after 2.42. What decides was not found.

```profile
7.97 1.08 PE L453 MATMUL T<-xg_sb,w_q 128*128 128x33 f32 x8 [2.42 <-DMA xg_sb<-xgT]
7.00:10.00 3.00, 2.03 (x17) 1.00 0.84 186
10.00:13.00 3.00, 3.00 (x28) 1.00 0.57 71
```

- A small transfer is late with the large ones ahead of it on its queue: the 8.5 KB write took at most 1.4 us in e9, 2.0 us to the broadcast's issue behind the 768 KB of stack1k (e5) and 3.9 behind these and 512 KB more (e1), as means over the cores.
- `x_sb` and `xg_sb` on ACT's queue landed late on the same cores (e4: ACT's first copy at 6.9 and `xg_sb` after 6.9 us on core 2; 4.3 and 5.0 on core 5), with runs of 260 bytes as with 520.
